# Another order of work in the first two steps of an attention block on eight cores: maxima before and between the query blocks, weight chunks split elsewhere

## The chip, the cores and the metric

The kernel runs on the eight cores of one Trainium2 chip. Each core takes 8 of the 64 batch elements and the cores exchange nothing; every core holds all the weights. The metric is device time of the slowest core, in microseconds (us); the times of before are 734.79, 734.87 and 735.71, median 734.87.

A core has five engines with queues of their own: PE (TensorE, matrix products into PSUM, which has 8 banks), DVE (VectorE), ACT (ScalarE), POOL (GpSimd) and SP (SyncE, which here only issues DMAs). Each works through its own list in order, and the lists are tied to each other by semaphores.

## The reference

For each element, `x` is 256 tokens x 320 features and the context 77 tokens x 192. All in float32:

```python
h1 = _ln(x, n1_g, n1_b)
x = _attn(h1, h1, q1, k1, v1, o1_w, o1_b, heads) + x            # self attention, 20 heads of 16
h2 = _ln(x, n2_g, n2_b)
x = _attn(h2, context, q2, k2, v2, o2_w, o2_b, heads) + x       # cross attention
h3 = _ln(x, n3_g, n3_b)
proj = h3 @ ff_w1 + ff_b1                                       # 320 -> 2560
a, g = jnp.split(proj, 2, axis=-1)
ff = a * jax.nn.gelu(g, approximate=False) @ ff_w2 + ff_b2      # 1280 -> 320
return ff + x
```

## The kernel before

Matrix products keep float32 accuracy by splitting each operand into a high part in f16 and the rest (a low part), and adding three products of parts: `by_feature` and `by_token` run 8 matmuls for each 128 output features or tokens of a 320-feature input. So every activation that goes into a product is written twice: its high part by ScalarE (`tr_hi_part`, `q2_hi_part`, `out_hi_part`), its low part by DVE or GpSimd (`tr_lo_part`, `q2_lo_part`, `out_lo`).

The eight elements of a core run through a pipeline of steps. In step i, written out by hand for every engine, element i is in self attention (`SELF`), i - 1 in cross attention (`CROSS`), i - 2 in the feed-forward part (`FFN`), and for element i + 1 queries, keys and values are made (`QKV`) and its score maxima found. There are no priorities or planner: what stands first in an engine's list is done first, and an engine that waits blocks all behind it. `ring` only hands out the PSUM slots (a slot is two banks) in the order of `units_of`, and `take` waits until the former user of a slot is done.

Softmax needs the row maximum ahead of the exponentials. For each of 10 pairs of heads `maxima1` (PE) multiplies queries and keys into a slot, and `reduce1` (DVE, a reduction over 1024 columns) takes the maximum; two slots alternate, so product n + 2 waits for reduction n. When all ten are done, `max_turn` transposes the result, `max_row` (ScalarE) writes it as a row, SP's `spread_max` sends it by two DMAs into row 63 of `q4`, and `scores1` can start for that element. The cross projection `q2` makes the queries of cross attention in three blocks of 128, 128 and 64 features, 8 matmuls each; SP's `spread_q2` sends their parts to `q42` by six DMAs (two tile shapes of three), and `maxima2` in the next step waits for that.

Step 0 (`step_second`) and step 1 (`step_third`) have no feed-forward part yet. In the time that it will take later they have other things to do: the weights of the feed-forward part come as raw float32, and `cut_w1(c)` (ten chunks) scales them and splits them, the high part on ScalarE and the low part on GpSimd; each chunk's high part waits for the low part of the chunk before it. `w1_constants` on DVE makes the factors for that. At the end of both steps `normalised_input` transposes the normalised input of element i + 2 into banks 4 and 5.

In SP's list of step 0 the row of maxima goes out ahead of `spread_q2`; in step 1 and later `spread_q2` comes first.

## Time and profile before

| | us |
|---|---|
| median of 3 runs | 734.87 (734.79 to 735.71) |
| the profiled execution | 734.03 |
| its span on the slowest core (core 0) | 732.5 |
| spans of the eight cores | 732.5, 731.4, 713.2, 717.5, 717.7, 715.4, 730.0, 730.9 |
| busy on core 0: PE, DVE, ACT, POOL | 641.3 (88%), 449.0 (61%), 315.1 (43%), 182.5 (25%) |

The span runs from the first to the last instruction; the profiled execution's own time is 1.5 us longer. The page gives for each group of instructions how long it was busy, the mean duration of one, and for how long the engine was idle just before them, with the instruction that ended most of that idle time. The timeline gives the start of each instruction or merged group and the same idle time in brackets. "PEclk" is the granted clock of TensorE as a share of 2.4 GHz. A PE that is busy isn't necessarily at its peak; PE waits show as idle time.

### The profile page before, as it was taken

The page shows a single profiled execution, that of the slowest core. Times are in us where ns is not written, and L with a number is a line of the kernel's source. Part 1 is how long each engine was busy: PE and PEld are TensorE (multiplying, and loading weights), DVE is VectorE, ACT ScalarE, POOL GpSimd, SP SyncE. Part 2 cuts the span into 40 slices and gives each one's busy share as a digit, 9 for nine tenths or more (in the row PEclk, how much of TensorE's full clock was granted, in tenths as well). Part 3 has the DMA queues.
Part 4 walks back from the last instruction along what each step waited for, and adds up shares of the span by engine and source line. Part 5 has one row for each costly group of instructions (what it writes and reads, how often), then busy time and mean ns, then how long its engine had stood idle before and what let it go on. Part 6 is the DMA issues. An engine that isn't in the chain of part 4 may idle for free.

```text
span 732.5 us, 17449 instructions; the slowest of 8 cores (713.2 to 732.5 us)
## 1 busy us (share of the span) xinstructions
PE 641.3 (88%) x5954; PEld 460.0 (63%) x5954; DVE 449.0 (61%) x968; ACT 315.1 (43%) x469; POOL 182.5 (25%) x188
## 2 busy tenths in 40 slices
PE   6789865697679999999999999999999988977897
PEld 6568542444345777567756875677577747854776
DVE  3843777557756665666767767776777566432421
ACT  0232334463555235642374347425743573325232
POOL 4036004203312311212231222222221223230321
PEclk9955785788668888888999999999999999998987
DMA  8850031124012201130115011400230011001000
GB/s 254 295 140 1 6 75 47 34 38 108 9 43 67 62 26 43 28 85 20 35 36 108 20 51 34 96 27 27 49 95 28 27 26 33 28 19 22 4 19 19
DMA packets 36901, 40.02 MB, mean 55 GB/s; under 512 B 10840, under 2 KB 31872, under 8 KB 36304
## 3 DMA queue, kind: packets, MB, share of 16 engines
q1 hardware_dynamic: 34416, 29.24, 15.6%
q10 hardware_dynamic: 2400, 9.67, 4.2%
q8 instruction: 51, 0.84, 0.5%
q14 instruction: 34, 0.28, 0.1%
HBM read 16.50 MB, written 2.62 MB: 26 GB/s over the span
## 4 chain that ended last, share of the span: by engine, by line
PE 69%; DVE 13%; issue 7%; ACT 4%; DMA 3%; SPq 2%; POOL 1%; DVEq 0%; ACTq 0%; POOLq 0%
PE ps L1096 37%; PE ps L1317 9%; PE ps L1226 5%; PE ps L1072 3%; PE ps L1147 3%; PE ps L1238 3%; PE ps L1089 3%; DVE m_q L1860 2%; PE ps L1198 2%; DMA probs<-in_v 2%; PE ps L1187 2%; ACT probs L841 1%; SPq L405 1%; PE ps L1168 1%; DVE m_q L1869 1%
## 5 line engine op out<-in xcount | busy, mean ns | idle before, releaser
L1096 PE MATMUL ps<-ah,w 128*128 128x256 f16 x960 | 163.8, 285 | 4.1 <-DVE ah L1785 2.3
L611 POOL TENSOR_TENSOR ff_l<-ff_g,ff_h 128x256 fp32r<-128x256 f32 x80 | 58.7, 733 | 274.5 <-ACT ff_h L877 269.4
L1860 DVE TENSOR_REDUCE m_q<-ps 128x4 f32<-128x1024 f32 x80 | 96.1, 1219 | 37.6 <-PE ps L1147 36.8
L1096 PEld LDWEIGHTS ps<-ah,w 128*128 128x128 f16 x960 | 97.7, 102 | 28.3 <-issue 12.7
L841 ACT ACTIVATE probs<-ps,sc 128x1024 f32<-128x1024 f32 x80 | 86.0, 1110 | 46.5 <-PE ps L1187 46.0
L1096 PE MATMUL ps<-al,w 128*128 128x256 f16 x320 | 91.2, 285 | 0.0
L867 ACT ACTIVATE ff_g<-ps,cvec,sc 128x256 f32<-128x256 f32 x80 | 45.1, 564 | 101.7 <-PE ps L1096 96.4
L1911 DVE SCALAR_TENSOR_TENSOR ff_g<-ps,cvec,ff_g 128x256 f32<-128x256 f32 x80 | 38.6, 482 | 77.0 <-ACT ff_g L867 73.4
L877 ACT ACTIVATE ff_h<-ff_g 128x256 fp32r<-128x256 f32 x80 | 33.3, 416 | 91.9 <-DVE ff_g L1911 89.2
L1317 PE MATMUL ps<-w_h,ff_h 128*128 128x320 f32 x160 | 57.2, 357 | 5.4 <-POOL ff_l L611 5.4
L850 ACT ACTIVATE probs<-ps,sc 77x1024 f32<-77x1024 f32 x40 | 44.4, 1110 | 24.8 <-PE ps L1198 24.7
L1820 DVE COPY o_raw<-ps 128x256 f32<-128x256 f32 x80 | 33.7, 421 | 33.6 <-PE ps L1238 19.0
L1317 PE MATMUL ps<-w_h,ff_l 128*128 128x320 f32 x160 | 50.7, 317 | 0.0
L1317 PE MATMUL ps<-w_l,ff_h 128*128 128x320 f32 x160 | 50.5, 315 | 0.0
L1226 PE MATMUL ps<-probs,v 128*32 128x256 f32 x640 | 46.8, 413 | 2.6 <-ACT probs L841 1.2
L1147 PE MATMUL ps<-k,q 63*128 63x256 f16 x320 | 37.9, 308 | 7.4 <-DVE m_q L1860 6.2
L1187 PE MATMUL ps<-q,k 64*128 64x256 f16 x320 | 34.4, 295 | 9.9 <-DMA q<-m_row 5.0
L570 POOL TENSOR_TENSOR rs<-ve,halfneg 128x2 f32<-128x2 f32 x24 | 16.8, 699 | 97.5 <-DVE ve L1759 97.5
L1096 PE MATMUL ps<-ah,wqkv_h 128*128 128x256 f16 x120 | 34.9, 291 | 4.3 <-DVE qk_l L1798 3.1
L597 POOL TENSOR_TENSOR o_l<-o_c,o_h 128x512 f16<-128x512 f32 x16 | 18.6, 1159 | 75.4 <-ACT o_h L857 75.4
L1317 PEld LDWEIGHTS ps<-w_h,ff_h 128*128 128x128 f32 x160 | 31.8, 199 | 8.0 <-issue 7.0
L1096 PEld LDWEIGHTS ps<-al,w 128*128 128x128 f16 x320 | 32.6, 102 | 4.3
(187 smaller groups left out, 1296.9 us busy)
## 6 DMA issues: line engine op xcount, KB each, us to landing
w<-in_w ACTq DMA_DIRECT2D x3, 1152.0 KB, 24.7
o_c<-o_raw SPq DMA_DIRECT2D x16, 192.0 KB, 3.6
x_in<-in_x SPq DMA_DIRECT2D x8, 320.0 KB, 3.0
xb<-in_x SPq DMA_DIRECT2D x8, 320.0 KB, 3.0
out<-late SPq DMA_DIRECT2D x8, 320.0 KB, 2.2
q<-qk_h SPq DMA_DIRECT2D x16, 128.0 KB, 2.6
o_c<-o_raw SPq DMA_DIRECT2D x16, 128.0 KB, 3.7
q<-q_h SPq DMA_DIRECT2D x16, 128.0 KB, 2.1
```

The lines of the kernel that those rows point to most:

```text
L611: nc.gpsimd.tensor_tensor(ff_l[:, m % 2], ff_g[:, m % 2], ff_h[:, m % 2].bitcast(f32), ALU.subtract).then_inc(ffl_done.sem, 1)
L841: nc.scalar.activation(probs[:, T % NP, :], flat[s][:, :], ACT.Exp, scale=sc[:, E1:E1 + 1]).then_inc(exp_done[0].sem, 1)
L850: nc.scalar.activation(probs[0:J, g, :], flat[s][0:J, :], ACT.Exp, scale=sc[0:J, E2:E2 + 1]).then_inc(exp_done[1].sem, 1)
L867: nc.scalar.activation(ff_g[:, m % 2], ps_ff1[m % 2][:, N:2 * N], ACT.Gelu, scale=sc[:, D3:D3 + 1], bias=cvec[:, C_W1 + NM + m:C_W1 + NM + ...
L1096: last = mm(dst, lhs, rhs, start=(n == 0), stop=(n == len(pairs) - 1))
L1147: last = mm(flat[s][:, (2 * h + q) * N:(2 * h + q + 1) * N], q4[64 * h:64 * h + 63, n, q * P:(q + 1) * P], k4[64 * h:64 * h + 63, n, :], s ...
L1187: last = mm(flat[s][:, (2 * h + k) * N:(2 * h + k + 1) * N], k4[64 * h:64 * h + 64, T, k * P:(k + 1) * P], q4[64 * h:64 * h + 64, T, :], s ...
L1226: last = mm(dst[32 * r:32 * r + 32, 0:N], v1[:, k, 4 * g + r, :], probs[:, T % NP, (2 * h + k) * N:(2 * h + k + 1) * N], start=(k == 0), s ...
L1317: last = mm(ps_f2[q][:, 0:D], lhs, rhs, start=(m == 0 and n == 0), stop=(m == NM - 1 and n == 2))
L1820: V.tensor_copy(o_raw[a][:, g, :], src[:, 0:N]).then_inc(o_copied[a].sem, 1)
L1860: V.tensor_reduce(m_q[0][:, :, n, :], flat[s].rearrange("p (g k) -> p g k", k=N), AX.X, ALU.max, negate=True).then_inc(max_red.sem, 1)
L1911: V.scalar_tensor_tensor(ff_g[:, m % 2], ps_ff1[m % 2][:, 0:N], cvec[:, C_W1 + m:C_W1 + m + 1], ff_g[:, m % 2], ALU.add, ALU.mult).then_in ...
```

## The change

It touches only the first two full steps and the slots that they use; the steps from the third on keep their order.

- Step 0, PE: maxima 6 moves ahead of the transposes of element 0's block, maxima 7 to 9 ahead of `q2`. `q2` is split into three calls of `q2_block`, and the maxima's turn stands behind the first. `values(1, ...)` writes to slot 2 (banks 6 and 7) and no longer to a slot of the ring.
- Step 0, DVE: `w1_constants` goes behind `out_norm`; `layer_norm` and `normalise` of element 2 go ahead of `q2_lo_part`, the copy of the values behind it. ScalarE takes the row of maxima ahead of `q2_hi_part`.
- Step 1, PE: the first output projection ahead of the second `spread_rec`, the second one behind all maxima; maxima 5 and 6 between the query blocks. DVE, ScalarE and GpSimd follow.
- `cut_w1`: chunks 0 to 4 in step 0 and 5 to 9 in step 1, at other places (before 0 to 3 and 4 to 9).
- In step 1 the cross maxima come one pair of heads later (`MAX2_AT_1`). New waits: on `v_copied` ahead of the first cross maxima, on `q2_lo` and on `resid[1]` ahead of the transposes of the next input.

```diff
+        MAX2_AT_1 = {3: (0, 1), 4: (2, 3), 5: (4, 5), 6: (6, 7)}
...
-                        + maxima_of(0, NT) + next_step)
+                        + maxima_of(0, NT) + next_step[0:1] + next_step[2:])
...
 (PE, maxima2)
+                    if e == 0:
+                        pe.wait_ge(v_copied.sem, v_copied.at(1))
...
 (PE, step 0)
-                maxima(4, 5)
+                maxima(4, 5, 6)
                 transposes(1, 0, flat[2])
-                maxima(6, 7)
-                q2(0, 3)
-                maxima(8, 9)
+                maxima(7, 8, 9)
+                q2_block(0, 0, 3)
                 max_turn(0, 1, flat[take(tab, ("mt", 0), 0)])
-                values(1, take(tab, ("v", 0), 0))
+                q2_block(1, 0, 3)
+                q2_block(2, 0, 3)
+                values(1, 2)
                 scores1(0, 1, take(tab, ("st", 0), 0))
+                pe.wait_ge(q2_lo.sem, q2_lo.at(0))
                 normalised_input(0)
...
 (PE, step 1)
                 maxima(0)
+                out_proj(0, 1, 2)
                 spread_rec(1, 0, take(tab, ("rb", 1), 1))
-                maxima(1)
-                out_proj(0, 1, 2)
-                maxima(2, 3)
+                maxima(1, 2)
+                transposes(1, 1, flat[2])
+                maxima(3, 4)
+                q2_block(0, 1, 2)
+                maxima(5)
+                q2_block(1, 1, 2)
+                maxima(6)
+                q2_block(2, 1, 2)
+                maxima(7, 8, 9)
                 out_proj(1, 0, 3)
-                maxima(4)
-                transposes(1, 1, flat[2])
-                maxima(5)
-                q2(1, 2)
-                maxima(6, 7, 8, 9)
                 max_turn(0, 2, flat[take(tab, ("mt", 0), 1)])
                 values(2, take(tab, ("v", 0), 1))
                 scores1(0, 2, take(tab, ("st", 0), 1))
+                pe.wait_ge(resid[1].sem, resid[1].at(0))
                 normalised_input(1)
...
 (DVE, step 0)
+                out_norm(0, 0, tab["rb", 0][0])
                 w1_constants()
-                out_norm(0, 0, tab["rb", 0][0])
...
                 maxima(7, 8, 9)
+                layer_norm(0, 2)
+                normalise(0, 2, 0)
                 q2_lo_part(0, 3)
-                layer_norm(0, 2)
-                copy_values(1, tab["v", 0][0])
-                normalise(0, 2, 0)
+                copy_values(1, 2)
...
 (ScalarE, step 1)
                 out_hi_part(0, 1)
+                cut_w1(5)
+                cut_w1(6)
                 out_hi_part(1, 0)
-                cut_w1(4)
-                cut_w1(5)
                 tr_hi_part(1, 1, flat[2])
-                cut_w1(6)
-                q2_hi_part(1, 2)
                 cut_w1(7)
                 cut_w1(8)
+                q2_hi_part(1, 2)
                 cut_w1(9)
```

PE in step 0, from the maxima ahead of the transposes to the first matmul of `q2`; `k,q` is a maxima product, `vecs,xhat` a transpose, `wq_h` the cross projection. Before:

```order
L1147 MATMUL ps<-k,q 128x256 [waits max_red,spread0]
L1147 MATMUL ps<-k,q 128x256 x3
L1089 MATMUL ps<-vecs,xhat 128x128 [waits ln_done1]
L1089 MATMUL ps<-vecs,xhat 128x128 x5
L1147 MATMUL ps<-k,q 128x256 [waits max_red,spread0]
L1147 MATMUL ps<-k,q 128x256 x3
L1147 MATMUL ps<-k,q 128x256 [waits max_red,spread0]
L1147 MATMUL ps<-k,q 128x256 x3
L1096 MATMUL ps<-ah,wq_h 128x256 [waits tr_lo1]
```

After:

```order
L1152 MATMUL ps<-k,q 128x256 [waits max_red,spread0]
L1152 MATMUL ps<-k,q 128x256 x3
L1094 MATMUL ps<-vecs,xhat 128x128 [waits ln_done1]
L1094 MATMUL ps<-vecs,xhat 128x128 x5
L1152 MATMUL ps<-k,q 128x256 [waits max_red,spread0]
L1152 MATMUL ps<-k,q 128x256 x3
L1152 MATMUL ps<-k,q 128x256 [waits max_red,spread1]
L1152 MATMUL ps<-k,q 128x256 x3
L1152 MATMUL ps<-k,q 128x256 [waits max_red,spread1]
L1152 MATMUL ps<-k,q 128x256 x3
L1101 MATMUL ps<-ah,wq_h 128x256 [waits tr_lo1]
```

Three maxima products, two of them of the last pairs (`spread1`), stand between the transposes and `q2`, where two stood, and one more stands ahead of the transposes.

PE in step 0, what stands around the turn of the maxima (`vecs,m_q`). Before:

```order
L1096 MATMUL ps<-ah,wq_l 64x256
L1147 MATMUL ps<-k,q 128x256 [waits max_red,spread1]
L1147 MATMUL ps<-k,q 128x256 x3
L1147 MATMUL ps<-k,q 128x256 [waits max_red,spread1]
L1147 MATMUL ps<-k,q 128x256 x3
L1177 MATMUL ps<-vecs,m_q 20x128 [waits max_red]
L1177 MATMUL ps<-vecs,m_q 20x128
```

After:

```order
L1101 MATMUL ps<-ah,wq_h 128x256
L1101 MATMUL ps<-ah,wq_l 128x256
L1185 MATMUL ps<-vecs,m_q 20x128 [waits max_red]
L1185 MATMUL ps<-vecs,m_q 20x128
L1101 MATMUL ps<-ah,wq_h 128x256
L1101 MATMUL ps<-al,wq_h 128x256
```

The turn moved from behind the whole projection and the last two maxima to behind its first block.

DVE in step 0, from the last three reductions on; `q_l` is the low part of `q2`, `stats`, `mv` and `xhat` belong to the normalisation of element 2. Before:

```order
L1860 TENSOR_REDUCE m_q<-ps 128x2x2 [waits max_done] x3
L1827 SCALAR_TENSOR_TENSOR q_l<-ps,cvec,q_h 128x256 [waits q2_hi]
L1827 SCALAR_TENSOR_TENSOR q_l<-ps,cvec,q_h 128x256
L1827 SCALAR_TENSOR_TENSOR q_l<-ps,cvec,q_h 64x256
L1749 BN_STATS stats<-x_in 128x6 [waits x_loaded]
L1749 BN_STATS stats<-x_in 128x6
L1753 COPY pace<-stats 128x1 [waits ln_stat0]
L1755 BN_AGGR mv<-stats 128x2 x2
L1759 TENSOR_SCALAR ve<-mv 128x2 [waits ln_stat0,ln_rstd0]
L1807 COPY v<-ps 128x320 [waits v_done,pv_done0] x2
```

After:

```order
L1879 TENSOR_REDUCE m_q<-ps 128x2x2 [waits max_done] x3
L1768 BN_STATS stats<-x_in 128x6 [waits x_loaded]
L1768 BN_STATS stats<-x_in 128x6
L1772 COPY pace<-stats 128x1 [waits ln_stat0]
L1774 BN_AGGR mv<-stats 128x2 x2
L1778 TENSOR_SCALAR ve<-mv 128x2 [waits ln_stat0,ln_rstd0]
L1792 TENSOR_SCALAR xhat<-x_in,mv,rs 128x320 [waits ln_rstd0,tr_done0]
L1792 TENSOR_SCALAR xhat<-x_in,mv,rs 128x320
L1795 TENSOR_SCALAR xhat<-x_in,mv,rs 128x64 x2
L1846 SCALAR_TENSOR_TENSOR q_l<-ps,cvec,q_h 128x256 [waits q2_hi]
L1846 SCALAR_TENSOR_TENSOR q_l<-ps,cvec,q_h 128x256
L1846 SCALAR_TENSOR_TENSOR q_l<-ps,cvec,q_h 64x256
```

The low part of `q2` moved behind the normalisation of the next input.

DVE in step 1, from the normalised block of element 1 on; `late<-ps` is the residual behind the second output projection. Before:

```order
L1773 TENSOR_SCALAR xhat<-x,mv,rs 128x320 [waits ln_rstd1,tr_done1]
L1773 TENSOR_SCALAR xhat<-x,mv,rs 128x320
L1776 TENSOR_SCALAR xhat<-x,mv,rs 128x64 x2
L1860 TENSOR_REDUCE m_q<-ps 128x2x2 [waits max_done]
L1901 SCALAR_TENSOR_TENSOR late<-ps,sc,xb 128x640 [waits oproj_done1,xb_done1,xb_done2]
L1783 TENSOR_TENSOR al<-ps,ah 128x512 [waits tr_hi1]
L1785 TENSOR_TENSOR ah<-ps,ah 64x256
L1860 TENSOR_REDUCE m_q<-ps 128x2x2 [waits max_done] x6
L1827 SCALAR_TENSOR_TENSOR q_l<-ps,cvec,q_h 128x256 [waits q2_hi]
L1827 SCALAR_TENSOR_TENSOR q_l<-ps,cvec,q_h 128x256
L1827 SCALAR_TENSOR_TENSOR q_l<-ps,cvec,q_h 64x256
L1749 BN_STATS stats<-x_in 128x6 [waits x_loaded]
```

After:

```order
L1792 TENSOR_SCALAR xhat<-x,mv,rs 128x320 [waits ln_rstd1,tr_done1]
L1792 TENSOR_SCALAR xhat<-x,mv,rs 128x320
L1795 TENSOR_SCALAR xhat<-x,mv,rs 128x64 x2
L1879 TENSOR_REDUCE m_q<-ps 128x2x2 [waits max_done] x2
L1802 TENSOR_TENSOR al<-ps,ah 128x512 [waits tr_hi1]
L1804 TENSOR_TENSOR ah<-ps,ah 64x256
L1879 TENSOR_REDUCE m_q<-ps 128x2x2 [waits max_done] x5
L1846 SCALAR_TENSOR_TENSOR q_l<-ps,cvec,q_h 128x256 [waits q2_hi]
L1846 SCALAR_TENSOR_TENSOR q_l<-ps,cvec,q_h 128x256
L1846 SCALAR_TENSOR_TENSOR q_l<-ps,cvec,q_h 64x256
L1879 TENSOR_REDUCE m_q<-ps 128x2x2 [waits max_done] x2
L1920 SCALAR_TENSOR_TENSOR late<-ps,sc,xb 128x640 [waits oproj_done1,xb_done1,xb_done2]
```

The residual of the second projection moved behind all ten reductions, and the low part of `q2` ahead of the last two.

## Rows read from the trace of the kernel before

**Rows 1.** The page, slowest core: busy us, mean ns | idle before.

```profile
span 732.5 us, 17449 instructions; the slowest of 8 cores (713.2 to 732.5 us)
...
L1860 DVE TENSOR_REDUCE m_q<-ps 128x4 f32<-128x1024 f32 x80 | 96.1, 1219 | 37.6 <-PE ps L1147 36.8
```

**Rows 2.** Busy time and granted clock by stretches, cores 0 and 2.

```profile
core 0: us, PE busy (x) PEld busy (x) DVE busy (x) ACT busy (x) POOL busy (x), PEclk, DMA share, GB/s
...
182.00:185.00 3.00, 1.02 (x8) 0.66 (x8) 3.00 (x7) 0.40 (x1) 1.13 (x2) 0.80 0.28 101
...
205.00:215.00 10.00, 7.85 (x68) 4.55 (x69) 4.47 (x9) 5.01 (x5) 2.74 (x2) 0.51 0.13 44
215.00:343.00 128.00, 125.71 (x1188) 84.71 (x1185) 84.09 (x184) 56.92 (x79) 28.59 (x32) 0.81 0.19 47
343.00:703.00 360.00, 331.23 (x3409) 245.70 (x3408) 224.88 (x481) 168.63 (x256) 90.17 (x103) 0.99 0.16 40
703.00:732.00 29.00, 24.82 (x173) 21.22 (x171) 4.76 (x9) 8.05 (x17) 6.54 (x9) 0.81 0.03 13
...
core 2: us, PE busy (x) PEld busy (x) DVE busy (x) ACT busy (x) POOL busy (x), PEclk, DMA share, GB/s
...
215.00:343.00 128.00, 123.10 (x1312) 88.32 (x1310) 95.78 (x208) 61.70 (x90) 31.58 (x36) 1.00 0.21 51
```

**Rows 3.** PE's waits, 101 to 143 us: total us, times, longest.

```profile
PE ps L1089 <- DVE xhat L1776: 5.6, 2, 4.8
```

**Rows 4.** Timeline of PE, second step: start us, us, engine, line [idle before <-releaser].

```profile
127.04 0.37 PE L1096 MATMUL ps<-ah,wq_h 128*128 128x256 f16 x1 [2.09 <-DVE ah L1785]
...
134.35 0.38 PE L1177 MATMUL ps<-vecs,m_q 128*20 128x128 f32 x2 [2.40 <-DVE m_q L1860]
...
138.23 0.39 PE L1187 MATMUL ps<-q,k 64*128 64x256 f16 x4 [1.33 <-DMA q<-m_row]
...
142.92 0.60 PE L1168 MATMUL ps<-k,q 63*128 63x77 f16 x11 [1.69 <-DMA q<-q_l]
```

**Rows 5.** Timeline of PE, third step.

```profile
173.31 2.08 PE L1096 MATMUL ps<-rec_part,sel 80*128 80x64 bf16 x36 [3.83 <-DVE rec_part L1885]
...
178.88 0.30 PE L1096 MATMUL ps<-wo_l,o_h 128*128 128x320 f16 x1
...
188.25 0.37 PE L1096 MATMUL ps<-ah,wq_h 128*128 128x256 f16 x1 [1.80 <-DVE ah L1785]
...
194.89 0.44 PE L1147 MATMUL ps<-k,q 63*128 63x256 f16 x4 [1.32 <-DVE m_q L1860]
...
198.17 0.50 PE L1177 MATMUL ps<-vecs,m_q 128*20 128x128 f32 x2 [1.71 <-DVE m_q L1860]
...
206.22 0.61 PE L1187 MATMUL ps<-q,k 64*128 64x256 f16 x4 [3.69 <-DMA q<-m_row]
```

**Rows 6.** Timeline of DVE, second step.

```profile
107.86 0.15 DVE L1603 TENSOR_SCALAR sc<-rp 128x1 f32<-128x1 f32 x1
...
108.53 0.23 DVE L1638 TENSOR_SCALAR gs<-vecs,sc 128x3 f32<-128x3 f32 x1
...
134.23 1.26 DVE L1827 SCALAR_TENSOR_TENSOR q_l<-ps,cvec,q_h 128x256 f16<-128x256 f32 x3
```

**Rows 7.** Timeline of ScalarE, second step.

```profile
131.56 1.19 ACT L803 ACTIVATE q_h<-ps,cvec 128x256 f16<-128x256 f32 x3 [1.72 <-PE ps L1096]
```

**Rows 8.** SP's DMA issues, second and third step.

```profile
135.32 1.62 SPq L469 DMA_DIRECT2D q<-m_row  x2
137.13 1.24 SPq L405 DMA_DIRECT2D q<-q_h  x2
...
199.45 1.20 SPq L405 DMA_DIRECT2D q<-q_h  x2
...
203.32 1.62 SPq L469 DMA_DIRECT2D q<-m_row  x2
```

**Rows 9.** Timeline of GpSimd, third step.

```profile
172.42 0.67 POOL L600 TENSOR_TENSOR o_h<-o_c,o_h 64x256 f16<-64x256 f32 x1
```

More of the change, by code:

```diff
@@ L211, in xattn_block, with max2_at @@
         QK_SELF, QK_CROSS = {7: 0, 8: 1}, {1: 2, 2: 3, 3: 4}
+        MAX2_AT_1 = {3: (0, 1), 4: (2, 3), 5: (4, 5), 6: (6, 7)}
+        def max2_at(i):
+            return MAX2_AT_1 if i == 1 else MAX2_AT
         def ctx_at(i):
@@ L1278, in kv2, with q2_block @@
                 by_token(slot[s][0:J, 1, 0:D], wkv2_h, wkv2_l, D, 2 * D, ct_h, ct_l, 1).then_inc(kv2_done.sem, 1)
+            def q2_block(m, e, s):
+                if m == 0:
+                    pe.wait_ge(tr_lo[1].sem, tr_lo[1].at(e))
+                c0, c1 = m * P, min((m + 1) * P, D)
+                last = by_feature(flat[s][0:c1 - c0, m * N:(m + 1) * N], wq2_h, wq2_l, c0, c1, ah[1], al[1])
+                if m == 2:
+                    last.then_inc(q2_done.sem, 1)
             def q2(e, s):
-                pe.wait_ge(tr_lo[1].sem, tr_lo[1].at(e))
                 for m in range(3):
-                    c0, c1 = m * P, min((m + 1) * P, D)
-                    last = by_feature(flat[s][0:c1 - c0, m * N:(m + 1) * N], wq2_h, wq2_l, c0, c1, ah[1], al[1])
-                last.then_inc(q2_done.sem, 1)
+                    q2_block(m, e, s)
             def ff1(m, e, bank_of):
@@ L1334, in attention @@
                             unread(FILL_MAX2[T], take_pv(0, 0, i, on, bank_of))
-                        for u in MAX2_AT.get(T, ()):
+                        for u in max2_at(i).get(T, ()):
                             maxima2(u, i - 1, on, ps_f2)
@@ L1934, in attention @@
                     if CROSS in on:
-                        for u in MAX2_AT.get(T, ()):
+                        for u in max2_at(i).get(T, ()):
                             reduce2(u, i - 1, ps_f2)
@@ L2045, in step_third @@
                 maxima(0)
-                out_norm(1, 0, tab["rb", 1][0])
-                maxima(1)
                 residual(0, 1, 2)
                 layer_norm(1, 1)
-                maxima(2)
+                out_norm(1, 0, tab["rb", 1][0])
                 normalise(1, 1, 1)
-                maxima(3)
+                maxima(1, 2)
+                tr_lo_part(1, 1, flat[2])
+                maxima(3, 4, 5, 6, 7)
+                q2_lo_part(1, 2)
+                maxima(8, 9)
                 residual(1, 0, 3)
-                tr_lo_part(1, 1, flat[2])
-                maxima(4, 5, 6, 7, 8, 9)
-                q2_lo_part(1, 2)
                 layer_norm(0, 3)
```

19 lines of the change are left out of this document (10 added, 9 removed).

## The prediction

> **What bounds the kernel now.** I read the page first, then the clock by stretches on two cores, then PE's waits in the two steps that the change touches, then the timelines of PE, DVE, ScalarE, SP and GpSimd there. The page gives the slowest core a span of 732.5 us and the eight cores 713.2 to 732.5 [rows 1]. The stretches show what separates the cores. On core 0 the granted clock drops to about 0.81 near 182 us, is 0.81 from 215 to 343, 0.99 from 343 to 703 and 0.81 again to the end; core 2 has 1.00 where core 0 has 0.81 [rows 2]. In those 128 us core 0 gets through 1188 matmuls and core 2 through 1312, so one us of such a stretch costs 1 - 1188/1312 = 0.094 us, 12.1 us in all. From 215 us on core 0 is bound by PE (busy 125.71 of 128 us): what the change saves before that should pass to the end nearly whole.
>
> The second and third step (roughly 101 to 207 us) are different: PE waits. In the second it stands 5.6 us for the normalised block `xhat` [rows 3] and 2.40 for the maxima's reductions [rows 4]; in the third 3.83 for the reciprocal's parts and 3.69 for the DMA that brings the row of maxima [rows 5]. The waits also cost clock: from 205 to 215 us, behind that last wait, core 0 was granted 0.51, its lower level (1.2 of 2.4 GHz) [rows 2].
>
> **The change, second step (query blocks of element 0, maxima of element 1).** Times are core 0's of before.
>
> 1. `w1_constants` moves behind `out_norm`. Its three small DVE operations ran from 107.86 to 108.76, in a wait for PE [rows 6]. Now these 0.9 us stand ahead of the first reduction, and hold the maxima and the output projection queued behind maxima 3. Bounds: 0 to +0.9. In return maxima 6 stand ahead of the transposes, in the long wait for `xhat`, so reduction 6 no longer waits for PE just ahead of the low split of `xhat`. I let the two cancel: the split still ends just before 127.04.
>
> 2. The cross projection `q2` started at 127.04, right behind the split [rows 4]. Now maxima 7, 8 and 9 precede it on PE, and 9 needs reduction 7, which DVE does only after the split. So PE waits one reduction, 1.22 us [rows 1], plus 0.44 for the product [rows 5]: q2 starts near 128.6, 1.5 us late. In return DVE does reductions 7, 8 and 9 back to back, 3 x 1.2 from 126.9, and the maxima's turn runs near 130.5, behind the first query block, not at 134.35 [rows 4]. Two query blocks and the values then lie beside the row's way over ScalarE, SP and DMA. Between 127.04 and 138.23 PE had 11.19 us, of which 2.40 and 1.33 were waits [rows 4]: 7.46 us of work. New: 127.04 + 1.2 (wait) + 7.46 - 0.3 (maxima 8 done already) + 0.5 (more of q2 at the lower level) = 135.9 for the scores of element 1, against 138.23.
>
> 3. What is late next is q2's own spread. The low part of q2 ended at 134.23 + 1.26 = 135.49 [rows 6]. Now q2 ends near 128.6 + 16 x 0.213 (256 columns at 1.2 GHz) + 0.4 (turn) + 8 x about 0.14 = 133.5; ScalarE's high part adds 1.19 [rows 7], the low part 1.26, signals some 0.4: 136.4, 0.9 later. But before SP was still busy with the row's two DMAs (135.32 + 1.62) and issued q2's from 137.13 [rows 8]; now those have left near 131. SP issues from 136.45. From that issue to the first cross maxima it took 142.92 - 137.13 = 5.79 us [rows 4, 8]; 136.45 + 5.79 = 142.2. I take 142.0, 0.9 earlier.
>
> 4. The cross maxima start at T = 3, not T = 2. Scores 3, which stood behind that wait, now stand ahead of it (0.6 at the lower level), and PE's stand for the first cross reductions (0.4) gets covered: -1.0. The new waits cost nothing by this reckoning: the transposes' wait for q2's low part ends at 136.4, as PE finishes the first scores; the values' copy is done by 137.3, far ahead of 142; and what queues behind the transposes, scores 1 and 2, finds its banks free, since the values moved to banks 6 and 7.
>
> Second step: -0.9 - 1.0 = -1.9. Bounds: +1.0 (q2's late start paid in full) and -4.0 (PE keeps its higher level through the first values as well).
>
> **Third step (query blocks of element 1, maxima of element 2),** the shift from the second left out.
>
> 5. The first output projection now precedes the second reciprocal's spread. Its low parts are ready at 172.42 + 0.67 = 173.09 [rows 9]. PE was idle to 173.31 and did spread, maxima, then the projection, ending near 179.1 [rows 5]. Now 16 matmuls of 0.267 (320 columns at 1.2 GHz) run from 173.2 to 177.5, 1.6 us sooner. Residual, statistics, second `out_norm` and `normalise` follow, the split ends near 186.2, and q2 starts at 186.4, not 188.25 [rows 5]: -1.9. Weight chunks 5 and 6 go into ScalarE's and GpSimd's idle time from 173 to `rstd` near 180.5. If they don't fit, `rstd` waits for a chunk of 768 columns; from 0.67 us for 256 columns [rows 9] that is at most +2.0.
>
> 6. q2 is cut into three blocks with maxima between. Before, four reductions stood behind q2 with PE at their pace (1.32 idle before one of them [rows 5]). Now reductions 3 to 7 run beside the blocks. q2 ends near 191.8, its low part at 194.9, the last reduction at 197.2, with the second output projection beside the last two. The turn comes near 197.3, against 198.17 [rows 5]: only -0.9.
>
> 7. The large term is SP's queue, where q2's spreads precede the row's DMAs. They went out from 199.45 on, the row's at 203.32 [rows 8], and the scores ran at 206.22 after 3.69 us of idle PE [rows 5]. Now SP starts at 195.0 and is through 3.8 us later, at 198.8, just after the row is ready. 198.85 + (206.22 - 203.32) = 201.75: -4.5. PE ends the values near 200.4, so 1.3 us of the wait remain. Bounds: -2.5 (q2's low part two us late) and -6.0 (the projections at the higher level).
>
> 8. The stretch of 205 to 215 at 0.51 [rows 2]: with 2.4 us less idle before it part may be granted more. Bounds +0.5 and -2.5; the exponentials limit the same stretch, so I take -0.5.
>
> Total: -1.9 - 4.5 - 0.5 = -6.9. The profiled execution took 734.03 (span 732.5, 1.5 around it), so 727.1; it is 0.84 under the median of the runs shown (734.87). Forecast: 728.0.
>
> **The rivals.**
> - *Limiter longer.* The saved waits make PE's load denser just where the 0.81 stretch begins, and it lasts longer on the slow cores. For it: it begins in this very step. Against: the same load after 343 us is granted 0.99 [rows 2], and the three timed runs lie within 0.92 us. Price 0.094 per us; it decides from 6.9 / 0.094 = 73 us more. One more stretch of 161 us (182 to 343) is +15.1: 743, slower.
>  The Trainium skill (TensorE: Matmul & The Clock Gate, under "Seeing it yourself") states that a peak-current limiter takes a whole die to 13/16 of the clock once three of its cores run dense matmuls, and holds it while the load lasts. The level agrees with 0.81; core 2 at 1.00 on the same die and the end at 343 do not. By that rule denser work could only meet the limiter earlier.
> - *Limiter shorter* or gone from the slow cores, which then end near core 2: 12 to 15 us more gained, near 715. Nothing but core 2's row speaks for it.
> - *Waits change places.* The cross projection behind the maxima eats the gain: second step +1.0, third -3.0, clock 0: 734.9 - 2.0 = 732.9. For it: q2 starts 1.5 us late and its low part ends later. Against: SP's queue is free by then.
> - *No effect at the end*, the cadence of the later steps absorbs it: 734.9. Against: PE busy 98% there.
>
> **Chances.** Forecast 0.62 (own range 723 to 731), waits change places 0.14, no effect 0.06, limiter longer 0.09, shorter 0.09. A difference under 0.2% (1.5 us) can't be told from none. Faster: 0.62 + 0.09 + two thirds of 0.14 = 0.80; same 0.06 + 0.05 = 0.11; slower 0.09. Range 720 to 735.
>
> **What would show it.** On PE in the second step: the turn of maxima behind the first query block, scores of element 1 without a wait for `m_row`, and 2 to 3 us of wait for q2's spread ahead of the first cross maxima. In the third: the wait for `m_row` down from 3.69 to about 1.3, on SP no gap between q2's issues and the row's, the scores of element 2 near 206.2 - 6.4 = 199.8. After that the same distances as before. I am wrong if q2's low part ends after 138 in the second step or after 196 in the third, or if the 0.81 stretch has another length.

## Result and the profile after

The change was forecast at 728.0 us (720 to 735). Side by side with before it took 718.88 us, before 734.99: ratio 0.9764, 95% interval 0.9736 to 0.9792. That is 16.1 us less, where the steps gave 6.9, and it lies outside the range. (One of the four executions of after, 757.41 us, had one whole die of four cores at a much lower clock; without it the median is 718.23, and such executions, of any kernel, are left out of what follows.) The profiled execution took 719.52.

The page of after, slowest core:

```profile
span 718.0 us, 17451 instructions; the slowest of 8 cores (710.0 to 718.0 us)
...
L1879 DVE TENSOR_REDUCE m_q<-ps 128x4 f32<-128x1024 f32 x80 | 96.0, 1218 | 30.3 <-PE ps L1152 30.0
```

Line 1879 answers to 1860 of before [rows 1]: the same 80 reductions at the same 1.22 us, but 7.3 us less idle time ahead of them. The work is unchanged, the waits are not. The spans of the cores draw together too: 713.2 to 732.5 before, 710.0 to 718.0 now.

The stretches of core 0 of after, with the columns of [rows 2]:

```profile
core 0: us, PE busy (x) PEld busy (x) DVE busy (x) ACT busy (x) POOL busy (x), PEclk, DMA share, GB/s
182.00:185.00 3.00, 1.81 (x12) 0.72 (x12) 2.50 (x4) 2.63 (x5) 0.64 (x1) 0.50 0.00 0
205.00:215.00 10.00, 8.79 (x110) 4.74 (x107) 7.37 (x21) 5.39 (x6) 1.21 (x2) 0.83 0.01 3
215.00:343.00 128.00, 123.63 (x1288) 90.90 (x1287) 93.33 (x198) 59.74 (x90) 31.86 (x37) 1.00 0.20 51
343.00:680.00 337.00, 309.45 (x3223) 227.67 (x3222) 208.97 (x452) 160.73 (x239) 85.55 (x97) 0.98 0.17 41
680.00:710.00 30.00, 25.41 (x181) 21.88 (x178) 5.24 (x10) 8.23 (x17) 6.84 (x10) 0.82 0.03 12
```

Here is the surprise. From 215 to 343 us core 0 was granted 0.81 before and got through 1188 matmuls [rows 2]; now it is granted 1.00 and gets through 1288. The eight cores all have 1.00 there.

TensorE of core 0 in the two steps (start us, us, [idle before <- releaser]):

```profile
127.12 0.61 PE L1152 MATMUL ps<-k,q 63*128 63x256 f16 x4 [2.24 <-DVE m_q L1879]
129.35 0.64 PE L1185 MATMUL ps<-vecs,m_q 128*20 128x128 f32 x2
134.97 0.39 PE L1195 MATMUL ps<-q,k 64*128 64x256 f16 x4
...
141.41 0.66 PE L1176 MATMUL ps<-k,q 63*128 63x77 f16 x12 [1.81 <-DMA q<-q_l]
...
170.84 0.43 PE L1101 MATMUL ps<-wo_h,o_h 128*128 128x320 f16 x1 [3.75 <-POOL o_h L605]
...
184.41 0.37 PE L1101 MATMUL ps<-ah,wq_h 128*128 128x256 f16 x1 [0.88 <-DVE ah L1804]
...
195.87 0.38 PE L1185 MATMUL ps<-vecs,m_q 128*20 128x128 f32 x2 [0.78 <-DVE m_q L1879]
...
200.35 0.39 PE L1195 MATMUL ps<-q,k 64*128 64x256 f16 x4 [1.93 <-DMA q<-m_row]
```

SP of core 0:

```profile
130.57 1.61 SPq L474 DMA_DIRECT2D q<-m_row  x2
...
135.61 1.24 SPq L410 DMA_DIRECT2D q<-q_h  x2
...
193.60 1.20 SPq L410 DMA_DIRECT2D q<-q_h  x2
...
197.46 1.62 SPq L474 DMA_DIRECT2D q<-m_row  x2
```

The maxima's turn of element 1 comes at 129.35 (134.35 before [rows 4]), the scores of element 1 run at 134.97 without a wait, the maxima's turn of element 2 comes at 195.87 (198.17) and the scores of element 2 at 200.35 (206.22 [rows 5]). All of this is the forecast's kind of gain, and its size.

To put both parts of the gain on one scale I measure, on every core, the time between marks that all the kernels have: the turns of the maxima on TensorE. Mean over eight cores of each profile, in us; (0) is the turn of element 0, (1) and (3) those of elements 1 and 2, (2) and (4) the first two cross turns, (5) the next turn and (13) the eighth behind that:

```
            0 to 1   1 to 2   2 to 3   3 to 4 |  0 to 4 |  4 to 13
before       56.57    18.07    45.95    20.23 |  140.83 |  339.5 on four cores, 355.2 on four
after        52.10    21.43    45.24    16.17 |  134.94 |  339.6 on all eight
```

So 5.9 us come from the two steps that were rewritten, and 15.7 us from a stretch at 0.81 that cores 0, 1, 6 and 7 had before and no core has now. The slowest core of before is one of those.

The two add up to 21.6 us, and core 0 alone went from 732.5 to 710.0. The metric gained less, since the slowest core of after is another, core 4 at 718.0: it reached mark 0 2.0 us later than core 0, took 1.4 us more for marks 0 to 4, and needed 163.1 us from mark 13 to its end where core 0 needed 158.3. Between the slowest cores of the two profiles 14.5 us are left.

### The profile page after: what moved, and what is told of

Its sections match the earlier page's. It is cut to its first block, busy times and chain, and to the rows that moved or that the text cites. A ratio compares the mean times of both kernels' runs of the same rounds, so it can differ in the third digit from the quotient of the medians.

```text
span 718.0 us, 17451 instructions; the slowest of 8 cores (710.0 to 718.0 us)
## 1 busy us (share of the span) xinstructions
PE 623.8 (87%) x5954; PEld 450.2 (63%) x5954; DVE 447.7 (62%) x968; ACT 314.2 (44%) x469; POOL 182.2 (25%) x188
## 3 DMA queue, kind: packets, MB, share of 16 engines
q1 hardware_dynamic: 34416, 29.24, 16.1%
## 4 chain that ended last, share of the span: by engine, by line
PE 66%; DVE 14%; issue 7%; DMA 5%; ACT 4%; SPq 2%; POOL 1%; DVEq 0%; ACTq 0%; POOLq 0%
PE ps L1101 35%; PE ps L1331 8%; PE ps L1234 4%; PE ps L1077 4%; PE ps L1152 3%; PE ps L1246 3%; DVE m_q L1879 3%; DMA q<-m_row 2%; PE ps L1094 2%; DMA probs<-in_v 2%; PE ps L1206 2%; ACT probs L846 2%; PE ps L1195 2%; DVE o_c L1911 1%; SPq L410 1%
## 5 line engine op out<-in xcount | busy, mean ns | idle before, releaser
L1101 PE MATMUL ps<-ah,w 128*128 128x256 f16 x960 | 159.2, 280 | 4.2 <-DVE ah L1804 2.3
L1101 PEld LDWEIGHTS ps<-ah,w 128*128 128x128 f16 x960 | 95.9, 100 | 26.5 <-issue 12.3
L1101 PE MATMUL ps<-al,w 128*128 128x256 f16 x320 | 89.4, 280 | 0.0
L1234 PE MATMUL ps<-probs,v 128*32 128x256 f32 x640 | 44.6, 397 | 2.8 <-ACT probs L846 1.4
L1195 PE MATMUL ps<-q,k 64*128 64x256 f16 x320 | 32.0, 278 | 10.2 <-ACT probs L846 6.6
L1888 DVE TENSOR_REDUCE m_q<-ps 128x6 f32<-128x462 f32 (+1 forms) x64 | 32.8, 554 | 5.5 <-PE ps L1176 4.7
```

The source lines that it names most:

```text
L1101: last = mm(dst, lhs, rhs, start=(n == 0), stop=(n == len(pairs) - 1))
L1195: last = mm(flat[s][:, (2 * h + k) * N:(2 * h + k + 1) * N], k4[64 * h:64 * h + 64, T, k * P:(k + 1) * P], q4[64 * h:64 * h + 64, T, :], s ...
L1234: last = mm(dst[32 * r:32 * r + 32, 0:N], v1[:, k, 4 * g + r, :], probs[:, T % NP, (2 * h + k) * N:(2 * h + k + 1) * N], start=(k == 0), s ...
```

## Experiments

Two questions: which edits bring the 5.9 us, and why has the 0.81 stretch gone? Theory A of the stretch: the two output projections of the third step, back to back on TensorE, set it off. Theory B: it hangs on the chip and the moment, and any shift can make it go.

**s0_only: the second step as after has it, the third as before has it** (with weight chunk 4 taken into the second step and the cross maxima one pair later, as in after).

> Only the new order of step 0 (with the cross maxima one pair later in step 1); step 1 keeps its old order, with weight chunk 4 taken into step 0. Between the turns of maxima 0, 1 (element 0, element 1, cross) the after kernel gained 4.5 us and gave 3.3 back, net -1.1 us, and this run should show the same -1.1. Theory A (the 0.81 stretch from 182 to 343 us is set off by the two output projections of step 1, which in the kernel before run back to back at full clock from 178 to 182): the stretch stays on cores 0, 1, 6 and 7 and the time is 734. Theory B (any shift of the first steps against each other removes it): the stretch is gone and the time is about 722.

**s1_only: the second step as before (with weight chunk 4 at its end), the third as after.**

> Only the new order of step 1; step 0 as before, weight chunk 4 at its end. The interval from the cross turn to the turn of element 2 should be 45.2 instead of 46.0 us and the next one 16.2 instead of 20.2, together -4.8 us. Theory A (projections back to back set off the 0.81 stretch): here they are apart, so the stretch is gone and the time is about 719 to 721. Theory B (any shift removes it): same. Theory C (it takes both steps): the stretch stays, 734.9 - 4.8 = 730.

**w1c_ahead: after, with the constants ahead of the normalised product again.**

```
-                out_norm(0, 0, tab["rb", 0][0])
                 w1_constants()
+                out_norm(0, 0, tab["rb", 0][0])
```

> The after kernel with the three constants of the weight scales put back ahead of out_norm in step 0, where they lay in DVE's wait for PE. My step 1 of the forecast let +0.9 us and a gain of the same size cancel. If the 0.9 us of DVE are on the path, the interval between the turns of element 0 and 1 gets 0.5 to 0.9 us shorter (51.2 to 51.6 instead of 52.1) and the cross turn comes earlier by the same; if the wait of ScalarE or GpSimd hides them, no change.

**after_again: after, unchanged.**

> The changed kernel once more, unchanged, for how often the 0.81 stretch from 182 to 343 us shows in it. Theory A and B: never in undisturbed executions, all cores end between 705 and 720 and the time is 716 to 720. If its absence was chance, some executions show cores near 725 to 730.

These four ran on one chip (number 4), beside before. Before fell in two groups there: 8 of its 18 executions at 719.7 to 722.4 us (median 721.4), with all cores at a mean granted clock of 0.90 or more, and 10 at 729.6 to 738.3, in which one to three pairs of cores (0 and 1, 2 and 3, 4 and 5, 6 and 7, always both of a pair) were at 0.88 to 0.89. Measured, medians of the executions without such a pair: s0_only 719.80 (one of 10 had such a pair), s1_only 716.21 (0 of 4), w1c_ahead 715.77 (0 of 10), after_again 715.89 (0 of 4). Means of the marks 0 to 4: s0_only 140.18, s1_only 136.63, w1c_ahead 135.47, after_again 135.33, before 140.83. So the third step alone carries 4.2 of the 5.9 us; the second carries 0.65 alone and 1.3 beside the third (s1_only against after_again). The constants cost nothing where they stand now (0 to 1: 52.06 against 52.10).

The one execution of s0_only with the stretch is the profiled one. Its spans by core, and the same stretch of a core with and a core without:

```profile
core 0: 714.5 us, clock 0.919
...
core 6: 726.9 us, clock 0.890
core 7: 730.7 us, clock 0.883
```

```profile
core 6: us, PE busy (x) PEld busy (x) DVE busy (x) ACT busy (x) POOL busy (x), PEclk, DMA share, GB/s
215.00:340.00 125.00, 122.70 (x1148) 82.66 (x1144) 81.78 (x180) 54.95 (x78) 28.55 (x32) 0.81 0.20 48
340.00:560.00 220.00, 211.09 (x2226) 152.37 (x2224) 157.96 (x335) 107.28 (x158) 53.60 (x61) 1.00 0.20 49
...
core 0: us, PE busy (x) PEld busy (x) DVE busy (x) ACT busy (x) POOL busy (x), PEclk, DMA share, GB/s
215.00:340.00 125.00, 120.26 (x1272) 86.24 (x1266) 93.27 (x204) 59.35 (x88) 31.62 (x36) 1.00 0.21 52
```

In 125 us 1148 against 1272 matmuls, as 1188 against 1312 in 128 us of before. Here cores 6 and 7 have it and 0 and 1, which had it in the profile of before, don't; in other executions of before it was 2 and 3 or 4 and 5. Which pair has it is not a matter of the program, which is the same on all eight.

**row_first: before, SP sends the row of maxima ahead of the cross queries in the third step too.**

```
-                if i == 0:
+                if i in (0, 1):
                     spread_max(0, i + 1)
                 if SELF in on:
                     spread_q2(i)
-                if QKV in on and i != 0:
+                if QKV in on and i not in (0, 1):
                     spread_max(0, i + 1)
```

> The kernel before; in the third step alone SP sends the row of maxima ahead of the spread of the cross queries (as it does in the second step). It prices step 7 of the prediction, SP's queue, by itself, and asks whether the 0.81 stretch hangs on the work of TensorE before it, which stays word for word. Theory of the queue: the wait for m_row (3.69 us on core 0 of before) goes to about 0.3, PE being free at 202.5 and the row landing near 202.4; so -3.4, the interval from the maxima's turn of element 2 to the next cross turn falls from 20.2 to about 16.8, and executions without a stretch come from 721.4 to about 718. The cross queries land 1.6 us later, which may give back up to 1.0. Rival (the queue is hidden, the exponentials set the pace): interval stays above 19, time 721. Theory A of the stretch (set off by the two output projections back to back on TensorE in the third step): the stretch stays as common as in the runs of before beside it. Theory B (any shift of the time makes it go): it is rare here too.

Measured: 721.48, before beside it 721.52; ratio 0.999 (0.9974 to 1.0005). Step 7 of the prediction, alone, is worth nothing. ScalarE of before, third step, says why:

```profile
196.36 1.29 ACT L775 ACTIVATE w<-w,gs 128x256 f32<-128x256 f32 x3
198.33 0.84 ACT L781 ACTIVATE w<-w 128x768 f16<-128x768 f32 x1 [0.68 <-POOL w L558]
199.08 1.29 ACT L775 ACTIVATE late<-late,gs 128x256 f32<-128x256 f32 x3
201.05 0.84 ACT L781 ACTIVATE w<-late 128x768 f16<-128x768 f32 x1 [0.68 <-POOL w L558]
201.80 0.36 ACT L819 ACTIVATE m_row<-ps 20x256 f16<-20x256 f32 x1
```

TensorE's turn was at 198.17 [rows 5], but the copy of the row stood behind three weight chunks until 201.80. The row was held twice: by ScalarE to 202.2 and by SP's queue to 203.32 [rows 8]. SP, TensorE of row_first, core 0:

```profile
201.71 1.63 SPq L469 DMA_DIRECT2D q<-m_row  x2
203.50 1.24 SPq L405 DMA_DIRECT2D q<-q_h  x2
```

```profile
204.62 0.43 PE L1187 MATMUL ps<-q,k 64*128 64x256 f16 x4 [2.78 <-DMA q<-m_row]
209.67 0.60 PE L1168 MATMUL ps<-k,q 63*128 63x77 f16 x11 [1.99 <-DMA q<-q_l]
```

The 0.9 us won on the row come back as a wait of 1.99 for the cross queries, which now leave last.

**chunks_late: after, with weight chunks 7 and 8 behind the high part of q2 on ScalarE again.**

```
                 tr_hi_part(1, 1, flat[2])
-                cut_w1(7)
-                cut_w1(8)
                 q2_hi_part(1, 2)
+                cut_w1(7)
+                cut_w1(8)
                 cut_w1(9)
                 max_row(0, 2, flat[tab["mt", 0][0]])
```

> The kernel after; in the third step ScalarE's weight chunks 7 and 8 stand behind its high part of q2, ahead of the row of maxima, as the kernel before has them. Theory of the chunks (before, the row's copy on ScalarE stood behind three chunks until 201.80 although TensorE's turn was at 198.17; it was held twice, by ScalarE and by SP's queue): the copy goes from 196.40 to about 199.4 (q_h ends at 191.75, three chunks of 2.1 to 2.7 follow), the row's DMAs from 197.46 to about 199.9, the wait for m_row from 1.93 to about 4.3, interval 3 to 4 from 16.1 to 18.5, time 715.9 + 2.4 = 718.3. Theory of the queue (step 7 of the prediction as written, SP alone): nothing changes, 715.9.

**chunks_early: before, with only the chunks moved** (4 to the end of the second step, 5 to 8 ahead of q2's high part, 9 behind it, and GpSimd's likewise).

> The kernel before; only the weight chunks of ScalarE and GpSimd move as in after: chunk 4 to the end of the second step, 5 and 6 behind the high part of the second output block, 7 and 8 ahead of the high part of q2, 9 alone between it and the row. Both theories: the row is ready at 198.6 instead of 202.2, but SP's queue still holds it until 203.32; interval 3 to 4 stays 20.3, time that of before (721.5). If the row was held by ScalarE alone it would fall by 3.

**chunks_row: chunks_early and row_first together.**

> chunks_early, and SP sends the row ahead of the spread of the cross queries in the third step (as in row_first, which by itself moved the time by 0.1%: the row went out at 201.71 instead of 203.32, still behind ScalarE's chunks). Theory of the double hold: the row goes out near 198.7, lands near 201.6, before TensorE is done with the values (201.8): the wait for m_row is gone (-2.8 against row_first); q2 goes out from 200.3, lands near 206.5 and costs about 1.5 of wait at the first cross maxima. Interval 3 to 4 about 17.5, time 721.5 - 3 = 718.5. Rival (exponentials or the cross queries set the end of this interval anyway): interval 19.5 or more, 721.

On one chip: before 721.3, chunks_late 717.94, chunks_early 721.44, chunks_row 719.64. The ratio of chunks_row to before, 0.9982 (0.9961 to 1.0003), doesn't part it from before; the marks do. (That chip, number 10, showed the stretch in one of 24 executions of before.) In chunks_late SP's queue is done at 200.1 and then waits for the row; ScalarE, SP and TensorE of core 0:

```profile
202.11 0.36 ACT L824 ACTIVATE m_row<-ps 20x256 f16<-20x256 f32 x1
```

```profile
199.50 0.60 SPq L415 DMA_DIRECT2D q<-q_l  x1
202.54 1.61 SPq L474 DMA_DIRECT2D q<-m_row  x2
```

```profile
205.44 0.46 PE L1195 MATMUL ps<-q,k 64*128 64x256 f16 x4 [4.29 <-DMA q<-m_row]
```

The wait is 4.29 us instead of 1.93, and marks 3 to 4 take 19.53 instead of 16.2; the time is 717.9 against after's 715.9 on chip 4. Moving the chunks alone (chunks_early) gains nothing since SP still holds the row; ScalarE and SP of chunks_early, core 0, behind a turn at 198.77:

```profile
199.30 0.37 ACT L819 ACTIVATE m_row<-ps 20x256 f16<-20x256 f32 x1 [2.20 <-PE ps L1177]
```

```profile
203.91 1.62 SPq L469 DMA_DIRECT2D q<-m_row  x2
```

The copy starts 0.53 us behind the turn, where in before it was 3.63; the DMAs still leave 4.2 us behind the copy's end. Freeing both (chunks_row) takes marks 3 to 4 from 20.2 to 18.1. Each hold alone hides the other. After removes both, and sends q2 early besides.

**proj_apart: before, with the second output projection behind the maxima in the third step.**

```
                 maxima(2, 3)
-                out_proj(1, 0, 3)
                 maxima(4)
...
                 maxima(6, 7, 8, 9)
+                out_proj(1, 0, 3)
                 max_turn(0, 2, flat[take(tab, ("mt", 0), 1)])
```

(and on DVE `residual(1, 0, 3)` behind maxima 9).

> The kernel before; in the third step alone the second output projection (element 0, cross) and its residual move behind the maxima, as after has them. Cross projection whole, SP's order and the second step stay. Theory A (the 0.81 stretch is set off by the two output projections back to back, 32 matmuls of 320 columns at full clock about 178 to 182 us): no stretch in any execution, all near 721.4 or some 1 us less, since the split of xhat comes 1 to 2 us earlier; the interval 3 to 4 stays 19 to 20. Theory B (the stretch hangs on the wait behind, 203 to 206 us, or on chance): the stretch stays as common as in before beside it, and the median is that of before.

**proj_near: after, with the second projection, its normalisation and its parts early again.**

```
                 maxima(1, 2)
+                out_proj(1, 0, 3)
                 transposes(1, 1, flat[2])
...
                 maxima(7, 8, 9)
-                out_proj(1, 0, 3)
```

> The kernel after; in the third step the second output projection stands early again, right behind maxima 1 and 2, with its normalisation, split parts and residual's inputs early too (the residual itself stays late). Theory A: the stretch at 182 us comes back in a good part of the executions (in a third or more, if before beside it shows it), with core spans 12 to 15 us above the others. Theory B: it stays away, as in the 18 undisturbed executions of after and its near relatives; time 715.9 to 718 (the normalise of element 0 waits for more, up to 2 us).

**burst_after: after, with 40 matmuls that nobody reads.**

> The kernel after with 40 matmuls of 256 columns added, whose product nobody reads, in the third step behind the second reciprocal's spread, ahead of maxima 1 and 2 (TensorE waits 2.45 us there in after). At the lower clock they are 40 x 0.213 = 8.5 us, at the higher 4.3: less the wait of 2.45 they delay by 2 to 6 us, but the clock may rise sooner. Theory A in its wide form (any dense stretch of TensorE at this place sets it off): the stretch of 0.81 comes back on pairs of cores, 12 to 15 us longer spans on top of the delay. Theory A in its narrow form (it takes the projections' own matmuls) or Theory B: no stretch, time 716 + 2 to 5.

The chip of row_first and these three (number 2) showed the stretch in 0 of 23 executions of before, so they tell only of the schedule there: proj_apart 720.67 (marks 0 to 4: 140.35), proj_near 723.49 (143.80), burst_after 716.1 (135.39). The last costs nothing that the marks show (after has 134.6 to 135.3): its 40 matmuls lie for the most part where TensorE waited. proj_near is the costliest of all: early in after's order, the second projection's normalisation stands ahead of element 1's residual, and marks 2 to 3 take 52.1 instead of 45.2.

**proj_apart2, proj_near2, row_first2:** the same kernels, on chip 4 again.

> proj_apart again (the kernel before with the second output projection of the third step behind the maxima), in the hope of a chip on which before beside it shows the 0.81 stretch from 182 us. Theory A (two projections back to back as the clock rises set it off): none here where before has it. Theory B (it hangs on the chip and on the moment, not on the projections): as common here as in before beside it. Without a stretch in before the run says only that the time stays near 720.7.

> proj_near again (the kernel after with both projections of the third step early and close together). Theory A: with before beside it showing the stretch, this shows it too, in a third or more of the executions. Theory B: not more often than after and its relatives, which never showed it in the runs so far. Without a stretch: 723.5 as before.

> row_first again (the kernel before, word for word until SP's first issue at about 199 us of the third step). What sets the stretch off at 182 us is the same here as in before, so by any theory in which the work ahead of 182 us decides, it is as common as in before beside it. If it is rare here and common there, it is chance, or hangs on what follows.

Before beside them showed the stretch in 5 of 6 executions, row_first2 in 2 of 3, proj_apart2 in 0 of 4 (718.98 to 722.73) and proj_near2 in 0 of 4. Theory A foretold that it stays away from proj_apart2, and not that it stays away from proj_near2.

**twin_proj: after, with the first projection done twice.**

```
                 out_proj(0, 1, 2)
+                pe.wait_ge(o_copied[1].sem, o_copied[1].at(0))
+                for q in range(KT):
+                    by_token(slot[3][:, q, 0:D], wo1_h, wo1_l, 0, D,
+                             o_h[0][:, :, q * P:(q + 1) * P], o_l[0][:, :, q * P:(q + 1) * P])
                 spread_rec(1, 0, take(tab, ("rb", 1), 1))
```

> The kernel after; in the third step the first output projection (16 matmuls of 320 columns) is done a second time right behind itself, into banks 4 and 5, where nobody reads it, so that two projections stand back to back as in the kernel before, the second as the clock rises. In proj_near the two also stood near each other, but with a wait between them that kept both at the lower clock. The 16 matmuls take 2.2 to 4.3 us, of which the wait of 2.45 ahead of maxima 1 covers most: schedule +0 to +2, 716 to 718. Theory A (a second dense projection as the clock rises sets the 0.81 stretch off): if the chip is one on which before shows it, it comes back here in a third or more of the executions (728 or more). Theory B (the moment in the span, or chance): it stays away.

Its chip (number 1) showed the stretch in 7 of 7 executions of before (733.9 to 736.7), and twin_proj in 0 of 4: 717.24. The clock rises within the second of the two, here on core 2:

```profile
core 2: us, PE busy (x) PEld busy (x) DVE busy (x) ACT busy (x) POOL busy (x), PEclk, DMA share, GB/s
...
177.00:180.00 3.00, 3.00 (x53) 2.36 (x51) 1.51 (x7) 0.00 (x0) 0.70 (x1) 0.95 0.19 39
```

TensorE is busy without a gap at nearly the full clock, and no 0.81 follows: two projections back to back, with the clock rising in the second, are not enough. But the run at the higher level is shorter than before's. Of the projections' matmuls ahead of 185 us, which take 0.30 us each at that level and 0.47 at the lower, before has 23 to 26 at the higher level, by core, and twin_proj 11 to 22 (counted under 0.40 us; 11 on core 2, where 36 small ones of the reciprocal follow without a gap). The narrower form of theory A, a run as long as before's, was therefore not tried. In the profile of s0_only the cores have 16 to 23, and the two with the stretch 23, as have two without it.

**qh_first: after, with SP's order of the cross queries changed** for elements 0 and 1: the spreads of `q_h` leave as soon as ScalarE has written it, those of `q_l` behind the low part.

```
+                    sp.wait_ge(q2_hi.sem, q2_hi.at(e))
+                    spread_whole(sp, q42, [src[:, 0:2, :] for src in (q2_h, q2_h)], q2_spread)
+                    spread_tail(sp, q42, [src[0:64, 2, :] for src in (q2_h, q2_h)], q2_spread)
+                    sp.wait_ge(q2_lo.sem, q2_lo.at(e))
```

> The kernel after; for elements 0 and 1 SP sends the four spreads of q_h as soon as ScalarE has written q_h and the two of q_l behind the low part, where it waited for the low part ahead of all six (five descriptors' issue, 3.8 us). In the second step SP starts at about 136.9 instead of 138.2, and is through at 140.6 or, by q_l, 2 x 0.6 behind 138.1, whichever is later; the wait of 3.10 us ahead of the first cross maxima falls to about 1.8. In the third step the queue is through 1.3 us earlier, and the row goes out when it is ready (196.9) instead of at 197.46: wait for m_row from 1.93 to 1.4. Theory (these two waits are on the path): -1.8, 714.1. Rival (the exponentials of the same stretch set its end, as TensorE's waits for probs of 0.6 to 1.6 us there suggest): -0.5 or less, 715.5.

Measured: 714.12, the ratio to before 0.991 (0.9881 to 0.9939) on a chip without the stretch. Core 0:

```profile
140.87 0.67 PE L1186 MATMUL ps<-k,q 63*128 63x77 f16 x12 [0.38 <-DMA q<-q_l]
...
198.39 0.39 PE L1205 MATMUL ps<-q,k 64*128 64x256 f16 x4 [1.32 <-DMA q<-m_row]
```

Both waits shrink, the first from 1.81 to 0.38. **after_3 and qh_first2** put it beside after on one chip.

> The kernel after, unchanged, beside qh_first on one chip: 715.9, no stretch from 182 us.

> qh_first again (SP sends q_h's spreads ahead of the wait for q_l for elements 0 and 1), beside after on one chip: 714.1, 1.8 under after; the rival that the first measurement was chance: within 0.7 of after.

There after took 714.6 and qh_first2 713.28 (ratios to before 0.9715, 0.9696 to 0.9734, and 0.9693, 0.9672 to 0.9714; before has the stretch there). The two intervals overlap, so the times alone don't part them; marks 0 to 4 do, 134.64 against 132.72, 1.9 us. One of after_3's four executions, at 732.04, had cores 0 to 3 at 0.87 to 0.90, so after is not immune to lower clocks.

**The stretch, counted** (executions in which a pair of cores had a mean clock under 0.90):

```
                       before   third step as before        projection apart   third step as after, or near it
first comparison       4 of 4                                                  after 0 of 3
chip 4                10 of 18  s0_only 1 of 10                                s1_only 0 of 4, w1c_ahead 0 of 10, after_again 0 of 4
chip 4, later          5 of 6   row_first2 2 of 3           0 of 4             proj_near2 0 of 4
chip 1                 7 of 7                                                  twin_proj 0 of 4, qh_first2 0 of 4, after_3 1 of 4 (both pairs of a die)
chip 2                 0 of 23  row_first 0 of 9            0 of 10            proj_near 1 of 10 (one core at 0.897), burst_after 0 of 4
chip 10                1 of 24  chunks_early 0 of 10, chunks_row 0 of 9        chunks_late 0 of 9, qh_first 0 of 4
```

(For the first comparison the profile shows the pairs; its other executions of before are put there by their times, 734.8 to 735.7. Where in the span the lower clock lies is seen only in the two profiles that have it, of before and s0_only; everywhere else the mean clock of the cores stands for it.)

## Why the prediction was wrong

**The step that failed is the one on the clock.** The prediction read the 0.81 stretch of core 0 [rows 2] as a property of the span that the change would leave in place: "After that the same distances as before". The rival in which it goes got a chance of 0.09, with "nothing but core 2's row speaks for it". Yet the rows said more: the stretch began in the very step that the change rewrites, at 182 us, between the two projections and the normalised block; half of the cores ran the same program without it; and the load after 343 us was no lighter. These rows gave no ground for taking it as kept. Its price was low too: 12.1 us for those 128 us from the counts of matmuls, 15.7 between marks 4 and 13, which measure the same work on both kinds of core. The rival's "12 to 15 us more gained, near 715" was the better forecast: 718.9 was measured, with core 4 of after 8 us behind core 0.

**Had before run without the stretch**, its time would have been 721.3 to 721.5 (medians on three chips), after's 715.9: 5.5 us less, against 6.9 forecast. By the marks 5.5 to 6.2.

1. *Constants:* bounds 0 to +0.9, taken as cancelled. They cost 0.0 (w1c_ahead). The long wait for `xhat` covers them.
2. *Second step's order:* turn forecast 130.5, it came at 129.35; scores forecast 135.9 without a wait, they ran at 134.97 without one. Right in kind, 1 us too careful.
3. *q2's spread:* the first cross maxima forecast at 142.0, measured 141.41 behind 1.81 us of wait, 5.80 us behind SP's issue at 135.61 (5.79 was taken from before).
4. *Second step's total:* -1.9 forecast. On core 0 it was -1.9 between marks 0 and 2, but on the mean of eight cores -1.1 (74.64 to 73.53). The slowest, core 4, stood 3.10 us there:

```profile
138.20 1.24 SPq L410 DMA_DIRECT2D q<-q_h  x2
...
145.12 0.67 PE L1176 MATMUL ps<-k,q 63*128 63x77 f16 x12 [3.10 <-DMA q<-q_l]
```

6.92 us from SP's first issue, not 5.80; cores 6 and 7 took 6.93 and 6.78, the other five 5.68 to 5.84. Why three cores took longer is open. The term was worked out on one core of eight and is 0.8 too large.
5. *First projection early:* q2 of element 1 forecast at 186.4, less the shift of 1.9: 184.5. Measured 184.41.
6. *Turn of element 2:* 197.3 - 1.9 = 195.4; measured 195.87.
7. *SP's queue:* scores of element 2 forecast at 201.75 - 1.9 = 199.85, measured 200.35; wait left 1.3 forecast, 1.93 measured. The sum is right to 0.5 us and the reason half: the text put the row as ready in before when the turn was done, and gave all 4.5 us to the queue. row_first shows that the queue alone gives nothing; ScalarE's chunks held the row to within 1.2 us of it. The term came out because the change moves the chunks as well.
8. *Clock from 205 to 215:* 0.51 became 0.83, with 110 matmuls instead of 68. Marks 3 to 4 fell by 4.1, 3.6 of it foretold by step 7 and 0.5 by this.

Of the rivals, "waits change places" did not come about, though q2's own spread did become the second step's last wait. "Limiter longer" did not come about either. The rule of the Trainium skill (TensorE: Matmul & The Clock Gate, under "Seeing it yourself"), that a peak-current limiter takes a whole die to 13/16 once three of its cores are dense and holds it while the load lasts, agrees in the level, 0.81. It differs here in the rest: pairs of cores fell, in several executions a single pair, and 0.81 ended near 340 us under an unchanged load (core 6 of s0_only: 1.00 from 340 to 560).

**What stays open.** That the edit takes the stretch away is shown: on chip 4 the three kernels with after's third step had it in 0 of 18 executions beside 10 of 18 of before, and on chip 1 the kernels with it had it in 1 of 12 beside 7 of 7. How is not settled. It hangs on the chip (0 of 23 to 7 of 7 with the same kernel), and it comes without before's order of work behind 199 us (row_first2, 2 of 3). Moving the second projection alone was enough for it to stay away (proj_apart2, 0 of 4 beside 5 of 6), but those are four executions, and s0_only, which leaves the projections where before has them, had it in only 1 of 10 beside 10 of 18. So it is not shown that the projection's place is what matters. Two projections close together in after's order (proj_near2) or back to back as the clock rises (twin_proj) do not bring it back, in four executions each. Not tried by themselves: the moment, a run at the higher level as long as before's, and a load of ScalarE, DVE and DMA like before's beside it.

## What to carry over

A stretch of lower clock that half of the cores have and half don't is not part of the schedule: price its going and its coming as large terms of the forecast, the more if it begins at the place that is edited, and look at every core's clock before one core's waits. Where a wait ends with a DMA, follow the datum back on every engine it passes: here ScalarE held the row of maxima for 3.1 us and SP's queue for 4.2, at the same time, and removing either alone gained nothing. And work a term out on several cores; one of eight gave 0.8 us more than the mean.

## What the runs showed of the hardware

- Chips differ: the same kernel took 721.5 us on one (23 of 23 within 717.8 to 723.7) and 733.9 to 736.7 on another (7 of 7); the longer spans are those of the cores with a mean granted clock of 0.89 or less.
- In the two profiles that show the 0.81 stretch both cores of a pair have it, and in every execution of before a low mean clock comes to both cores of a pair. A stretch costs 7.8 us between marks 4 and 5 (64.48 against 56.65) and 7.9 between 5 and 13.
- After's profile shows a second place, near the end: core 0 is granted 0.82 from 680 to 710. Core 0 of before had 0.81 there too [rows 2].
- 40 matmuls of 256 columns put into a wait of TensorE (burst_after) cost nothing that the marks show: 135.39 between 0 and 4, where after has 134.6 to 135.3.
